# Elastic attention: the third norm's turns behind weights times V

**Trace summary.** The page is one execution under the profiler, slowest core; times in us unless marked ns, Lnnn a source line. Parts: engine busy times, 40 slices in busy tenths (PEclk is TensorE's granted clock), DMA queues, the critical chain, the costliest instruction groups (busy, mean ns, idle before and its releaser), DMA issues.

```text
span 1167.3 us, 33992 instructions
## 1 busy us (share of the span) xinstructions
PE 1107.0 (95%) x13103; PEld 917.9 (79%) x13103; DVE 718.9 (62%) x2223; ACT 757.9 (65%) x3351; POOL 568.9 (49%) x858
## 2 busy tenths in 40 slices
PE   5689998899999999989999999999999999999898
PEld 4569887777777556448999999999899899898677
DVE  8435655666766304357877777877777777776201
ACT  1145554777777534528888887887788888787321
POOL 2124675554454685427655446555456555546200
PEclk9869998999999999999999999999999999999999
DMA  8133002100000000000000000000000000000000
GB/s 261 30 61 70 1 2 51 33 1 2 2 2 2 1 1 1 1 22 28 3 3 3 3 3 2 3 3 3 2 3 3 3 3 3 3 2 3 1 31 31
DMA packets 34737, 19.86 MB, mean 17 GB/s; under 512 B 24593, under 2 KB 32017, under 8 KB 34577
## 3 DMA queue, kind: packets, MB, share of 16 engines
q1 hardware_dynamic: 34432, 17.20, 5.5%
q10 hardware_dynamic: 144, 0.49, 0.1%
HBM read 15.12 MB, written 1.77 MB: 14 GB/s over the span
## 4 chain that ended last, share of the span: by engine, by line
PE 83%; DVE 5%; ACT 3%; issue 1%; POOL 0%; DVEq 0%; ACTq 0%; POOLq 0%
PE banks L1762 8%; PE banks L1814 7%; PE banks L1774 7%; PE banks L1830 5%; PE banks L1542 5%; PE banks L1802 4%; PE banks L1849 4%; PE banks L2213 3%; PE banks L2170 3%; PE banks L1807 3%; PE banks L1202 2%; PE banks L1239 2%; PE banks L1854 2%; PE banks L1260 2%; PE banks L1015 2%; PE banks L1790 2%
## 5 line engine op out<-in xcount | busy, mean ns | idle before, releaser
L2137 POOL TENSOR_TENSOR e_W<-e_W,e_RS 128x384 f32<-128x384 f32 x256 | 205.1, 827 | 263.1 <-DVE e_RS L2018 263.1
L1954 ACT ACTIVATE e_W<-banks,e_MX 128x128 f32<-128x128 f32 x768 | 268.9, 389 | 16.6 <-DVE e_MX L2006 15.1
L1954 ACT ACTIVATION_READ_ACCUMULATOR e_W<-banks,e_MX 128x1 f32 x768 | 176.2, 229 | 0.0
L1948 ACT COPY e_PT<-banks 128x512 f32<-128x512 f32 x128 | 70.0, 588 | 75.0 <-PE banks L1814 74.7
L1814 PE MATMUL banks<-ident,e_W 128*128 128x128 f32 x768 | 108.1, 275 | 2.6 <-POOL e_W L2137 1.4
L1762 PE MATMUL banks<-XT,e_wqk 128*128 128x141 f32 x768 | 106.4, 288 | 2.0 <-ACT e_K L1943 1.8
L1516 POOL TENSOR_TENSOR f_W<-f_W,e_RS 128x423 f32<-128x423 f32 x64 | 56.3, 891 | 93.3 <-DVE e_RST L1495 83.0
L1762 PEld LDWEIGHTS banks<-XT,e_wqk 128*128 128x128 f32 x768 | 96.1, 190 | 4.3 <-issue 2.5
L1774 PE MATMUL banks<-e_wv,XT 128*128 128x192 f32 (+1 forms) x512 | 95.1, 329 | 0.0
L1814 PEld LDWEIGHTS banks<-ident,e_W 128*128 128x128 f32 x768 | 87.0, 143 | 6.4 <-DVE e_ON L2043 3.2
L2006 DVE TENSOR_REDUCE e_MX<-banks 128x3 f32<-128x384 f32 x128 | 65.4, 552 | 41.3 <-PE banks L1802 41.3
(11 more groups left out here) (323 smaller groups left out, 2735.6 us busy)
## 6 DMA issues: line engine op xcount, KB each, us to landing
xp<-in_patches_dram SPq DMA_DIRECT2D x4, 768.0 KB, 8.9
H<-in_h_dram SPq DMA_DIRECT2D x1, 1728.0 KB, 11.1
out_dram<-H SPq DMA_DIRECT2D x6, 288.0 KB, 2.3
m_hid<-in_e_gu_dram SPq DMA_DIRECT2D x1, 1536.0 KB, 8.8
m_hid<-in_e_o_dram SPq DMA_DIRECT2D x4, 192.0 KB, 6.1
e_wqk<-in_e_qk_dram SPq DMA_DIRECT2D x8, 96.0 KB, 2.6
e_wqk<-in_e_qk_dram SPq DMA_DIRECT2D x24, 32.0 KB, 2.3
e_wv<-in_e_v_dram SPq DMA_DIRECT2D x4, 192.0 KB, 2.7
```

The lines of the kernel that those rows point to most:

```text
L1948: nc.scalar.copy(PT[:, 4 * u:4 * u + 4, :], bank[4 + u][:, 0:4 * P]).then_inc(s_pa, 1)
L1954: ex = nc.scalar.activation(W[n % 2][:, t, :], bank[i][:, x * P:(x + 1) * P], ACT.Exp, bias=MX[:, t:t + 1], accum_out=SM[n % 2][:, t:t + 1])
L2137: nc.gpsimd.tensor_tensor(x, x, RS[n % 2][:, 3 * i:3 * i + 3].unsqueeze(2).broadcast_to([P, 3, P]), ALU.mult).then_inc(s_nm, 1)
```

**Old kernel.**

| | before |
|---|---|
| median of 3 runs | 1170.02 us (1169.67 to 1172.3) |
| profiled execution, its own time | 1169.02 us |
| its span in the trace | 1167.3 us |
| TensorE busy | 1107.0 us (95%) |
| ScalarE busy | 757.9 us (65%) |
| VectorE busy | 718.9 us (62%) |
| GpSimd busy | 568.9 us (49%) |

**Computes.**

```python
def _attn_branch(xp, w_qkv, w_proj, b_proj, keep_heads, keep_ch):
    qkv = (xp @ w_qkv).reshape(B2, N, 3, H, hd).transpose(2, 0, 3, 1, 4)     # H = 12 heads of 16
    q, k, v = (qkv[0] * hmask, qkv[1] * hmask, qkv[2] * hmask)
    a = jax.nn.softmax(jnp.einsum('bhnd,bhmd->bhnm', q, k) * scale, axis=-1)
    o = jnp.einsum('bhnm,bhmd->bhnd', a, v).transpose(0, 2, 1, 3).reshape(B2, N, C)
    return (o @ w_proj + b_proj) * cmask
...
x = x + attn_out
nl2 = _ln(x[:B2], n2l_g, n2l_b)          # the third norm of the kernel
ns2 = _ln(x[B2:], n2s_g, n2s_b)
m_large = _mlp_branch(nl2, ...)
```

**Patch.** In TensorE's list of a step, `attend` moves from behind the third norm's turns to ahead of them. No other engine's list changes.

```diff
                             out_project(n - 2)
+                        if 1 <= n <= B:
+                            attend(n - 1)
                         if n == 2:
                             pe.wait_ge(sf_pq, 4 * n)
                             for k, i in enumerate(REST2):
                                 forward_second(pe, bank[4][:, 2 * k * P:2 * (k + 1) * P], i)
                         if n in back3_at:
                             pe.wait_ge(sf_v, 2 * min(n, B - 1) + 2)
                             if n - 1 in back3_at:
                                 pe.wait_ge(s_r3, back3_at[n - 1][-1] + 1)
                             for k, i in enumerate(back3_at[n]):
                                 back_third(pe, bank[6][:, k * C:(k + 1) * C], i)
                         if n in forward3_at:
                             pe.wait_ge(sf_pq, 4 * min(n, B))
                             pe.wait_ge(s_e3, forward3_at[n][0])
                             for k, i in enumerate(forward3_at[n]):
                                 forward_third(pe, bank[4][:, 2 * k * P:2 * (k + 1) * P], i)
-                        if 1 <= n <= B:
-                            attend(n - 1)
                         if n + 2 < B:
                             if n in back3_at:
                                 pe.wait_ge(s_r3, back3_at[n][-1] + 1)
                             project_qk(n + 2)
```

**After the run.** The edit cost 0.9% of the run time.

| | before | after |
|---|---|---|
| median | 1169.85 us (1168.91 to 1172.3, 4 runs) | 1180.35 us (1179.88 to 1182.55, 4 runs) |
| ratio to before | | 1.009, 95% interval 1.007 to 1.011 |
| span of the profiled execution | 1167.3 us | 1178.3 us |
| TensorE busy | 1107.0 us | 1111.9 us |

The change costs 10.5 us, or 0.9%. TensorE is busy 4.9 us longer with the same 13103 matmul records: some of them ran slower. That is the first sign that waits are not the whole of it.

What follows compares the result with a forecast made beforehand. The prediction took TensorE to bound the stage; added waits of 3.2 + 1.2 + 2.2 + 1.0, given as about 7 us, with a little taken off for unseen slack, led to 1176.5 us, range 1171 to 1180.5.

Steps and rivals of the forecast that it cites:

- Nothing can be gained ahead of weights times V: Ahead of `attend`: no wait to save, since it would start at once behind the out projection, where back turns start now.
- The way to the other side: Adds return during forward turns, the gap ahead of each group disappears: 0.2 us won per sample, only last samples pay, 1170 us.
- The residual add uncovered ahead of the projection of Q and K: `project_qk` starts 2.7 us after the back turns' place, not 2.42: 0.25 us lost in a steady sample, about 3.2 together.
- The release from VectorE: Between the end of VectorE's residual add and the start of `project_qk`: estimated at 0.2 us.
- The evacuation hidden in steady steps, but not in the one with two forward tiles: ScalarE's evacuation ends at 3.8 us, ahead of transposes at 4.3; only the sample with two forward tiles loses, about 1.2 us.
- The last steps, where no projection stands between the turns and the next transposes: Transposes waiting for the evacuation in the last samples start at 4.0 us instead of 2.9: 1.1 us lost, twice.
- the final out projection: At the stage's end: the last `attend` evacuation, queued on VectorE behind a later add, costs it about 1 us more.

**Why the prediction was right on the side and the range, and what its sum missed.**

The prediction was 1176.5 us, slower, in a range of 1171 to 1180.5. Measured were 1180.35 us, 10.5 us above before, just inside the range. That it lies inside is in part luck: 3.7 us of the loss have no term in the sum, and the range had 0.15 us left at its upper end.

**The main cause, shown.** Weights times V, 1.6 us of matmuls that wait for nothing, had covered two pieces of work of other engines on the third norm's turns: VectorE's residual add and ScalarE's evacuation. Moved ahead of the turns, it covers neither; in most steps the projection of Q and K still hides the evacuation, in step 11 only in part, and in the last steps nothing does. TensorE, which sets the pace of the stage, waits instead: 6.2 us in the traces. Behind the longest of these waits, three of 1.36 to 1.54 us in the last three steps, its granted clock falls, which costs another 3.7 us. With the old order put back in the last three steps alone, these took 26.40 us in the trace, as before, instead of 32.81. With useless matmuls put into those waits, the waits' stretches kept their lengths (5.07, 5.07, 5.26 us) but the clock stayed at full speed, and the same steps took 29.14 us.

**"Nothing can be gained ahead of weights times V": right.** Its operands are ready when the out projection ends; it starts at once in the place where the turns stood, and no step gets shorter. The way to the other side that the prediction named, 0.2 us won per steady step and 1170 us in all, did not come about: six steady steps took 74.18 us instead of 73.27.

**The residual add uncovered ahead of the projection of Q and K: right, a little oversized.** Forecast were 0.25 us in a steady step and about 3.2 us in all; measured are 0.15 us, and 2.2 us for steps 3 to 13 without step 11. The release from VectorE had been put at 0.2 us; the projection starts 0.99 us behind the first back turn (365.33 - 364.34), which leaves 0.06 us for it on top of the 0.93 us to the end of the add. The rows of these hand-overs show less than 0.2 us; in the kernel before, too, the transposes of step 15 start 0.05 us after the end of the evacuation that they wait for (373.95 - 373.90). With the back turns alone put ahead again, this loss vanished.

**The evacuation hidden in steady steps, but not in the one with two forward tiles: right.** Forecast 1.2 us there, measured 1.17. In a steady step the evacuation ends 3.79 us behind the place where the group begins, as forecast, and the next transposes start at 4.11. Forecast were 4.3 (its own figures, 2.67 and 1.71, give 4.4); the projection of Q and K overlaps with the transposes, which start 1.54 us behind its start and not 1.71.

**The last steps, where no projection stands between the turns and the next transposes: right as waits.** Forecast 1.1 us twice and 1.0 us at the final out projection; measured 0.94 twice and 0.86.

**The step that failed is what the sum left out.** It took every matmul behind a longer wait at the duration it had before, where all rows of these steps are at a granted clock of 1.00. After the waits of 1.36, 1.36 and 1.54 us the granted clock of the next stretches was 0.80, 0.68 and 0.52, and they took 1.56, 0.73 and 1.39 us longer. That 3.7 us is the larger part of what the last three steps lost, and the reason why the time lies at the edge of the range. The waits alone sum to 6.2 us. The forecast terms for them, 3.2, 1.2, 2.2 and 1.0 us, add up to 7.6 us, not to the 7 that the prediction gives as their sum.

The page "TensorE: Matmul & The Clock Gate" of the Trainium skill, section "What's actually happening", says that the engine's clock has two levels, 1.2 and 2.4 GHz, with the low one for an idle engine. The traces agree on the levels: in the slow stretch behind the final wait the granted clock is 0.52, and 24 score records that take 1.00 us at full clock take 1.79 us behind the first wait.

**The new order of the matmuls is not needed for the low clock.** In the kernel before, with its order untouched and only the evacuation made longer, a wait of 1.38 us was followed by the same 1.79 us for the scores.

**What stays open.** Not every such wait is followed by a low clock, and what decides it no run shows. Of the seven waits of 1.35 us or more that the traces have in the last three steps, six were. With the forward turns alone behind weights times V, one wait of 1.35 us was and the next, of 1.36 us, was not. The wait of step 11, 1.08 us in the changed kernel, was not either. Behind the stage all eight traces have the same wait of 1.89 or 1.90 us ahead of the same 36 matmuls. In five of them, among them the kernel before and the changed kernel, the matmuls took 6.09 us at a granted clock of 1.00, and in three 7.77 us at 0.78. Here are the kernel before, and the same kernel with the evacuation made longer by 0.31 us:

```profile
424.79 6.09 PE L1605 MATMUL banks<-m_w,m_hid 128*128 128x192 f32 x36 [1.89 <-ACT XT L908]
...
425.03 7.77 PE L1610 MATMUL banks<-m_w,m_hid 128*128 128x192 f32 x36 [1.89 <-ACT XT L909]
```

So the time of a run can hold drops of the clock outside the last steps too, and the split into 6.2 and 3.7 us is read from single traces. The granted clock of the repeated runs, over the whole execution, points the same way as the traces: 0.974 to 0.978 in the four runs of the changed kernel, 0.980 to 0.987 in the fourteen runs with the waits filled, and 0.977 to 0.985 in 34 runs of the kernel before.

**What to carry to other kernels.**

Independent work on the bounding engine belongs between a hand-over to another engine and the instruction that waits for it to come back; before moving such a block, ask whom it covers where it stands. Look separately at the last rounds of a pipeline: there the other fillers are missing, and the same move cost 2.50 us in one of them against 0.15 us in a steady one. A wait on TensorE can cost more than its length (0.94 us of added wait, and 1.56 us behind it), so price the matmuls behind it at the low clock too, at least in the range.

**What the hardware showed that was not expected.**

A wait of 1.36 us in a stage where TensorE had run at a granted clock of 1.00 for more than 100 us was enough to be followed by a stretch at 0.80, and 1.4 us of useless matmuls in its place kept the clock at 1.00 and made the last steps 3.7 us shorter. Waits of 0.73 us and of 1.08 us were not followed by a lower clock, and one of 1.36 us was not. A wait of 1.89 us, the same in all traces, was followed by one in three of eight.
